# A four-layer graph network: normalisation in halves, score weights folded in a later stage, weight sums moved back, and a reordered lead-in and tail

### What is the reference?

```python
h = relu(layernorm(x)); x = x + L0(h, adj)   # x@W_seq, scores by a1/a2, softmax, @W_out + b_out, elu
h = relu(layernorm(x)); x = x + L1(h, adj)   # 8 heads W, a1, a2, softmax, elu, then relu(@W1+b1) .. @W4+b4
h = relu(layernorm(x)); x = x + L2(h, adj)
h = relu(layernorm(x)); x = x + L3(h, adj)

# L2
w_norm = (weight - mean(weight)) / std(weight, ddof=1)
weight_q = round(abs(clip(w_norm / wgt_alpha, -1, 1)) * 7) / 7 * sign(w_norm) * wgt_alpha
x = round(minimum(input / act_alpha, 1) * 15) / 15 * act_alpha
support = relu(x @ weight_q)
support_q = round(minimum(support / act_alpha2, 1) * 15) / 15 * act_alpha2
output = adj @ support_q
```

### What was edited?

In the first stage the normalisation of a chunk is cut in two (`norm_begin`: the statistics, up to the variance; `norm_end`: from the square root on), and these are issued in two successive tiles; the square root moves in ScalarE's program. The score weights of layer 1 are no longer made there with GpSimd and VectorE, but in the fused stage on VectorE, one half ahead of the loop and one behind tile 1. The sums over the weight of layer 2 move from steps 0 to 10 to steps 6 to 16 of the fused stage. In the joint stage the first four divisions go from GpSimd to VectorE, the mix is issued one tile further ahead, the scalars move behind the lead-in, both roundings go from GpSimd into VectorE's instruction behind them, and in the tail the product stands before the transpose of the next tile, with ScalarE's order to match.

```diff
 # prepare
-            pool.wait_ge(w1_in, 64)
-            for j in range(2):
-                if j:
-                    pool.wait_ge(w1_folded, j)
-                weighted(pool, w1_prod, k.w1, av1[:, j, :]).then_inc(w1_multiplied, 1)
...
-                if c + 1 < NC and s < 2:
-                    statistics(CH * (c + 1) + 2 * s)
-                    statistics(CH * (c + 1) + 2 * s + 1)
-                if c + 1 < NC and s == 1:
-                    norm(c + 1)
-                if t in (6, 10):
-                    j = (t - 6) // 4
-                    dve.wait_ge(w1_multiplied, j + 1)
-                    fold(dve, k.w1, k.heads[1], j, w1_prod).then_inc(w1_folded, 1)
+                if t == 0 or s == CH - 1 and c + 2 < NC:
+                    first = CH if t == 0 else CH * (c + 2)
+                    statistics(first)
+                    statistics(first + 1)
+                if s == 0 and c + 1 < NC:
+                    statistics(CH * (c + 1) + 2)
+                    statistics(CH * (c + 1) + 3)
+                    norm_begin(dve, k, c + 1, stats, stats_in, Chain(dve, ln, CHUNK_LN * (c + 1)))
+                if s == 1 and c + 1 < NC:
+                    norm_end(dve, k, c + 1, Chain(dve, ln, CHUNK_LN * (c + 1) + 1), sd_made)
...
+            root(0)
             for t in range(2):
                 normed(t)
             h_transposed(0)
             for t in range(NT):
                 straight(t)
+                if t % CH == 0 and t + CH < NT:
+                    root(t // CH + 1)
 # middle
+            for j in range(2):
+                sp.dma_start(av[:, j, :], k.a[1][j].unsqueeze(0).to_broadcast([P, D])).then_inc(av_in, 16)
...
-                if n in (1, 3):
-                    pe.wait_ge(wsum if n == 1 else wsq, 1)
-                    pe.matmul(psS[:, n // 2:n // 2 + 1], k.ones[:], st[:, n - 1:n], start=True, stop=True).then_inc(wtot, 1)
+                if n in (8, 12):
+                    j = (n - 8) // 4
+                    pe.wait_ge(wsq if j else wsum, 1)
+                    pe.matmul(psS[:, j:j + 1], k.ones[:], st[:, 2 * j:2 * j + 1], start=True, stop=True).then_inc(wtot, 1)
...
-                if n == 3:
+                if n == 10:
                     act.wait_ge(wsteps, 2)
                     act.activation(sq[:], wt, ACT.Square, accum_out=st[:, 2:3]).then_inc(wsq, 1)
-                if n == 8:
+                if n == 14:
                     act.wait_ge(wsteps, 3)
...
-            weight = {0: weight_sum, 2: weight_centred, 4: weight_variance, 8: weight_scaled, 9: weight_clipped, 10: weight_rounded}
+            weight = {6: weight_sum, 8: weight_centred, 12: weight_variance, 14: weight_scaled, 15: weight_clipped, 16: weight_rounded}
+
+            def score_weights(j):
+                weighted(dve, prod, k.w1, av[:, j, :]).then_inc(folded, 1)
+                dve.wait_ge(folded, 2 * j + 1)
+                fold(dve, k.w1, H, j, prod).then_inc(folded, 1)
+                dve.wait_ge(folded, 2 * j + 2)
 
             dve.reciprocal(k.den[:], k.den[:]).then_inc(inverted, 1)
+            dve.wait_ge(av_in, 32)
+            score_weights(0)
             dve.wait_ge(k.wout_in, 32)
             for n in range(LAST):
...
                     residual(n)
+                if n == 1:
+                    score_weights(1)
 # late
-            for g in range(-8, SLOTS):
-                if within(g + 8):
-                    divided(g + 8)
-                if within(g - 5):
-                    h_round(g - 5)
-                if within(g - 7):
-                    y_round(g - 7)
+            pool.wait_ge(a_made, OWN)
+            for t in range(OWN, NT):
+                divided(pool, t)
...
-                dve.tensor_scalar(xq[t % 2][:], h[t % CH][:], -MAGIC, None, ALU.add).then_inc(x_ready, 1)
+                dve.tensor_scalar(xq[t % 2][:], h[t % CH][:], MAGIC, -MAGIC, ALU.add, ALU.add).then_inc(x_ready, 1)
...
-                dve.tensor_scalar(k.Q[:, t, :], y[t % 2][:], -MAGIC, None, ALU.add).then_inc(q_made, 1)
+                dve.tensor_scalar(k.Q[:, t, :], y[t % 2][:], MAGIC, -MAGIC, ALU.add, ALU.add).then_inc(q_made, 1)
...
-            for g in range(-7, SLOTS):
+            for g in range(-8, SLOTS):
                 c, s = divmod(g, CH)
+                if g == 0:
+                    scalars()
...
-                if within(g + 7):
-                    mixed(g + 7)
+                if within(g + 8):
+                    if g + 8 < OWN:
+                        divided(dve, g + 8)
+                    mixed(g + 8)
...
+                if within(g - 7):
+                    rectified(g - 7)
                 if within(g - 6):
                     q_copied(g - 6)
-                if within(g - 7):
-                    rectified(g - 7)
...
+                if within(g - 7):
+                    product(g - 7)
                 if within(g - 6):
                     q_turn(g - 6)
-                if within(g - 7):
-                    product(g - 7)
```

More of the change, by code:

```diff
@@ L127, in prepare @@
         hT = [sb(f"hT0_{s}", [P, KT, P], F32) for s in range(3)]
-        w1_prod = k.wout
-        av1 = k.rc[:].rearrange("p t q h -> p (t q h)").rearrange("p (j n) -> p j n", j=2)
         ps_a = [pb(f"adj_ps{s}", [P, HALF, P]) for s in range(2)]
@@ L139, in prepare @@
             sem(f"s_{n}") for n in ("a8_made", "marked", "g_done", "e_taken", "g_taken", "adj_turned", "adj_taken"))
-        folded, w1_in, w1_multiplied, w1_folded, a_out = (sem(f"s_{n}") for n in ("folded", "w1_in", "w1_multiplied", "w1_folded", "a_out"))
+        folded, w1_in, a_out = (sem(f"s_{n}") for n in ("folded", "w1_in", "a_out"))
         stats, stats_in, ln, sd_made = (sem(f"s_{n}") for n in ("stats", "stats_in", "ln", "sd"))
@@ L163, in _ @@
                 sp.dma_start(k.w1[:, :, j, 0:HD], k.w[1][:, HD * j:HD * j + HD].rearrange("(k p) n -> p k n", p=P)).then_inc(w1_in, 16)
-            for j in range(2):
-                sp.dma_start(av1[:, j, :], k.a[1][j].unsqueeze(0).to_broadcast([P, D])).then_inc(w1_in, 16)
             for i, ap in enumerate((k.s_adj, k.s_wgt, k.s_act, k.s_act2)):
@@ L173, in _ @@
             sp.wait_ge(sc_in, 64)
+            sp.wait_ge(w1_in, 32)
             for s in range(3):
@@ L221, in transposed @@
                                          k.E[:, cols].unsqueeze(1).to_broadcast([P, HALF, P]), ALU.mult, ALU.add).then_inc(a_taken, 1)
-            def norm(c):
-                chunk_norm(dve, k, c, stats, stats_in, Chain(dve, ln, CHUNK_LN * c), sd_made)
             for t in range(CH):
                 statistics(t)
-            norm(0)
+            chunk_norm(dve, k, 0, stats, stats_in, Chain(dve, ln), sd_made)
             dve.wait_ge(wl_in, 64)
@@ L262, in root @@
                 act.activation(k.sd[:, cs], k.rv[:, cs], ACT.Sqrt).then_inc(sd_made, 1)
-                act.wait_ge(ln, CHUNK_LN * (c + 1))
             def normed(t):
-                if t % CH == 0:
-                    root(t // CH)
+                act.wait_ge(ln, CHUNK_LN * (t // CH + 1))
                 if t >= 2:
@@ L355, with norm_begin @@
 CHUNK_LN = 7
-def chunk_norm(dve, k, c, stats, stats_in, did, sd_made, scale=None):
+def norm_begin(dve, k, c, stats, stats_in, did):
     cs = slice(CH * c, CH * c + CH)
-    rs, nm = k.rstd[:, cs], k.nmr[:, cs]
     dve.wait_ge(stats, CH * c + CH)
@@ L368, in chunk_norm, with norm_end @@
     did(dve.tensor_scalar(k.rv[:, cs], k.mv[:, cs, 1], EPS, None, ALU.add))
+def norm_end(dve, k, c, did, sd_made, scale=None):
+    cs = slice(CH * c, CH * c + CH)
+    rs, nm = k.rstd[:, cs], k.nmr[:, cs]
     dve.wait_ge(sd_made, c + 1)
@@ L374, in chunk_norm @@
     did(dve.scalar_tensor_tensor(nm, k.mv[:, cs, 0], -1.0, rs, ALU.mult, ALU.mult))
+def chunk_norm(dve, k, c, stats, stats_in, did, sd_made, scale=None):
+    norm_begin(dve, k, c, stats, stats_in, did)
+    norm_end(dve, k, c, did, sd_made, scale)
 def weighted(eng, prod, w, a):
@@ L740, in middle @@
         wsum, wsq, wtot, wsteps, wroot = (sem(n) for n in ("w_sums", "w_squares", "w_totals", "w_steps", "w_root"))
+        av_in, folded = sem("w1_av_in"), sem("w1_folded")
         wt = k.abc[0][:]
         sq = sb("wt_squares", [P, KT * D], BF16)
+        av = sb("av1", [P, 2, D], F32)
+        prod = k.abc[1][:].rearrange("p (k n) -> p k n", k=KT)
         st = sb("wstat", [P, 8], F32)
@@ L812, in value @@
                         pe.wait_ge(v_taken, 2 * (t - 1) + s + 1)
+                    else:
+                        pe.wait_ge(folded, 2 * s + 2)
                     for f in range(KT):
@@ L1019, in late, with divided @@
             sem(f"m_{n}") for n in ("layer", "relu", "product", "x", "stats", "stats_in", "ln", "sd"))
-        s_sc, h_made, h_capped, h_rounded, x_ready, q_turned, qT_made, s_done, y_made, y_capped, y_rounded, q_made = (
-            sem(f"q_{n}") for n in ("scalars", "h", "h_capped", "h_rounded", "x", "turned", "qT", "support", "y", "y_capped", "y_rounded", "made"))
```

(41 more changed lines are left out.)

### What did one profiled run look like?

One profiled execution on the slowest core, in us unless ns is written; L12 is line 12 of the kernel. 1 busy time (PEld: TensorE's weight loads), 2 busy tenths in 40 slices (PEclk: granted clock), 3 DMA queues, 4 the chain that ended last, 5 costly groups with the idle time before them and its releaser, 6 DMA issues. The chain is left out here.

```text
span 1388.0 us, 42433 instructions
## 1 busy us (share of the span) xinstructions
PE 1265.2 (91%) x19442; PEld 985.6 (71%) x19442; DVE 950.1 (68%) x1250; ACT 815.2 (59%) x769; POOL 154.2 (11%) x155
## 2 busy tenths in 40 slices
PE   5785999999999987999599999995899699999998
PEld 4674999999999983667499999994454244444444
DVE  5776999999999965674699888874566576221111
ACT  4565999999999923554489998951574333000000
POOL 0110000000000003330000000004022353111100
PEclk9998999999999998999799999997899699999999
DMA  9753011111111001100101000104300000000111
GB/s 348 254 194 125 33 47 49 42 54 37 59 37 59 33 5 67 38 31 25 62 34 35 34 34 34 34 4 149 132 1 1 0 1 1 0 0 0 46 38 38
DMA packets 25529, 76.98 MB, mean 55 GB/s; under 512 B 2912, under 2 KB 5856, under 8 KB 20224
## 3 DMA queue, kind: packets, MB, share of 16 engines
q1 hardware_dynamic: 25360, 74.40, 15.0%
HBM read 61.61 MB, written 12.78 MB: 54 GB/s over the span
## 5 line engine op out<-in xcount | busy, mean ns | idle before, releaser
L558 ACT ACTIVATE neg<-abc,bc 128x2048 int8<-128x2048 f32 x282 | 536.5, 1988 | 5.8 <-PEq L417 5.8
L698 PE MATMUL att_ps<-pair,AT 128*128 128x66 f16 x4096 | 370.3, 192 | 12.9 <-DVE neg L615 12.6
L698 PEld LDWEIGHTS att_ps<-pair,AT 128*128 128x128 fp8e4 x4096 | 366.4, 98 | 15.8 <-issue 9.9
L700 PE MATMUL att_ps<-pair,neg 128*128 128x132 f16 x4096 | 370.7, 221 | 0.0
L700 PEld LDWEIGHTS att_ps<-pair,neg 128*128 128x128 fp8e4 x4096 | 367.8, 96 | 0.0
L694 PE MATMUL att_ps<-pair,pos 128*128 128x66 f16 x4096 | 263.0, 193 | 12.8 <-DVE pos L618 10.6
L694 PEld LDWEIGHTS att_ps<-pair,pos 128*128 128x128 fp8e3 (+1 forms) x4096 | 261.1, 97 | 14.3 <-issue 12.9
L694 PE MATMUL att_ps<-pair,neg 128*128 128x66 f16 x4096 | 262.8, 194 | 0.5 <-issue 0.5
L694 PEld LDWEIGHTS att_ps<-pair,neg 128*128 128x128 fp8e3 (+1 forms) x4096 | 261.3, 98 | 0.7 <-issue 0.7
L615 DVE TENSOR_TENSOR neg<-neg,AT 128x2048 int32<-128x2048 int32 (+1 forms) x104 | 220.5, 2121 | 0.3
L605 DVE TENSOR_SCALAR neg<-abc,bc 128x2048 uint8<-128x2048 f32 x102 | 129.3, 1280 | 0.0
(11 more groups left out here) (209 smaller groups left out, 1533.6 us busy)
## 6 DMA issues: line engine op xcount, KB each, us to landing
abc<-a_dram SPq DMA_DIRECT2D x24, 1024.0 KB, 4.7
abc<-in_adj SPq DMA_DIRECT2D x8, 1024.0 KB, 7.9
stage<-in_adj SPq DMA_DIRECT2D x8, 1024.0 KB, 5.6
X<-in_x SPq DMA_DIRECT2D x4, 1024.0 KB, 14.9
a_dram<-a SPq DMA_DIRECT2D x16, 256.0 KB, 5.6
x_dram<-x1b SPq DMA_DIRECT2D x16, 256.0 KB, 2.0
X<-x_dram SPq DMA_DIRECT2D x4, 1024.0 KB, 10.2
S<-a_dram SPq DMA_DIRECT2D x4, 1024.0 KB, 14.3
```

Of the source, the lines that this page charges most:

```text
L558: last = act.activation(neg[:, c, :].bitcast(I8), abc[h % 2][:], ACT.Sign, bias=k.bc[:, 0, c, h:h + 1])
L698: pe.matmul(ps[:, bank, o:o + 2 * W], k.AT8[:, c, cols].bitcast(FP8), pair[b][:, c, 0].rearrange("p l w -> p (l w)"), start=first, stop=la ...
L700: last = pe.matmul(ps[:, bank, o:o + 4 * W], neg[:, c, cols].bitcast(FP8), pair[b][:, c, 1:3].rearrange("p s l w -> p (s l w)"), start=Fal ...
```

### How long did it take before?

| what | before |
|---|---|
| median of three runs | 1385.3 us (1381.98 to 1385.67) |
| the profiled execution, its own time | 1389.93 us, span 1388.0 us |
| TensorE (PE) busy, share of the span | 1265.2 us, 91% |
| VectorE (DVE) busy | 950.1 us, 68% |
| ScalarE (ACT) busy | 815.2 us, 59% |
| GpSimd (POOL) busy | 154.2 us, 11% |
| PE busy in the stretch 20 to 40 us, 40 to 60 us | 15.58 us, 17.83 us |
| PE busy in 520 to 540 us, 540 to 560 us, 560 to 580 us | 15.53 us, 15.74 us, 20.00 us |
| PE busy in 960 to 980 us, 980 to 1000 us, 1080 to 1100 us | 7.37 us, 18.45 us, 13.21 us |
| granted clock in the last three | 0.50, 0.98, 0.50 |

### What was expected?

It took TensorE's stalls in the three touched stages as the bound: 8 + 4 + 8 + 5 = 25 us gained, 23 of them kept, giving 1362 us with a range of 1350 to 1374 us.

### Faster or slower?

The kernel now needs 1.4% less time.

The changed kernel takes 1364.2 us (median; 1362.5 to 1366.8) against 1385.5 us: a ratio of 0.9856, 95% interval 0.9831 to 0.9881, 21 us less. Its profiled execution took 1366.82 us with a span of 1365.0 us.

The account below looks back on a forecast made before the run.

Parts of the forecast that it names:

- 8 us for the first stage: First stage: 8 of TensorE's 11.5 us of waits for masks and for the tile before one go.
- 4 for the fused: Fused stage: the weight sums' waits of 2.5 and 4.3 us go, score folds on VectorE cost some; net 4 us.
- 13 for the joint stage: Joint stage: 8 us from the start of its tiles and 5 us from its end, in the sum.
- the normalisation no longer holds VectorE: First stage: split into two halves, the normalisation stops holding VectorE while ScalarE makes the square root.
- of 11.5 us of waits 8 are gained, one of them by the fold's leaving: First stage: TensorE waits 7.8 us for masks, 3.7 for a tile; 8 us go, one wait with the second score fold.
- the 3.5 us set aside for ScalarE being held: First stage: only 8 of 11.5 us counted, since the square root may now hold ScalarE a little.
- The wait that the forecast gave to VectorE's second score fold: First stage: one of TensorE's waits, blamed on the second score fold, was to leave with that fold.
- the two waits that leave: Fused stage: TensorE's waits for the weight's sums, 2.5 and 4.3 us, were to fall away.
- The tail: Joint stage's end: a tile goes from 3.96 to about 3.2 us, 4 us over six tiles; rounding without GpSimd 1 more.
- The lead-in: Joint stage's start: earlier mix and first divisions on VectorE gain about 7 us, scalars moved out 1 more.
- 2.2 us a tile over four tiles: Joint stage's start: tiles follow each other by 2.2 us instead of 3.9, about 7 us over four tiles.
- The rival: Each stage's start: VectorE becomes the later engine and TensorE waits, about 1392 us; chance of slower 0.03.

### Why was the prediction right in its sum, and wrong in its terms?

The time forecast, 1362 us (1350 to 1374), met 1364.2 us. Its terms, 8 us for the first stage, 4 for the fused and 13 for the joint stage, were 15.1, about 0 and 8.5 us in the two profiled executions. The errors cancelled, and it was luck that the sum came out so close.

**The main cause of the gain is the first stage**: 15.1 of the 23.0 us between the two profiled executions. VectorE made a chunk's normalisation in one piece and waited up to 3.2 us in it for ScalarE's square root, which stood late in ScalarE's program; in the second chunk a multiply on GpSimd held it for 4.2 us more. The mask of the next tile is written behind the normalisation in VectorE's program, so TensorE waited 11.5 us in all (1.5 of them at a mask that GpSimd's second multiply held for 2.0 us), and did part of the work behind two of the gaps at the lower of its two clock levels. With the kernel before changed in this normalisation alone, the last transpose of the stage started 13.5 us earlier in the trace and the kernel took 1376.3 us in place of 1385.5 (the profiled execution of the kernel before was 4.4 us slower than its median, so that traces show about 4 us more than times). From the kernel with the joint stage alone changed, 1379.1 us, to the whole change it is 14.9 us, and the fused stage gives none of them.

- *Forecast: the normalisation no longer holds VectorE.* Right, but not because it was cut in halves. With the halves issued one behind the other in the changed kernel, and the square root left at its new, earlier place, the kernel took 1364.4 us, as good as with the cut, and VectorE's waits for the root were 1.4 us in place of 9.7. The order of ScalarE's program is what freed VectorE. The statistics, issued earlier, go with it; they weren't tried apart, nor was the new order without the cut tried while GpSimd still multiplied.
- *Forecast: of 11.5 us of waits 8 are gained, one of them by the fold's leaving.* This step failed, in size: 15.1 us. Nearly all of the waits left (0.5 us remains), the 3.5 us set aside for ScalarE being held were not lost, and the forecast had no term for the clock: the 20 us windows from 40 and from 80 us on were granted 0.86 and 0.91 before and 1.00 after. The waits account for about 11 us, and the other 4 are work that runs at the upper level now: TensorE's busy time up to the last transpose fell from 95.5 to 91.3 us. The wait that the forecast gave to VectorE's second score fold was GpSimd's: the mask instruction itself took 2.00 us in place of 0.28 beside the multiply.
- *What the forecast did not see: GpSimd inside VectorE's chain.* An instruction of 0.17 us took 4.38 us beside GpSimd's multiply for the score weights and ended with it. With both multiplies and the folds behind them moved out, and the normalisation as it was, the stage was 7.6 us shorter in the trace (the kernel 2.3 us by the medians, 1383.2 against 1385.5, the fused stage giving back 1.7). The 7.6 and the 13.5 us overlap, since the earlier square root also takes that instruction out of the multiply's way: with the normalisation moved and the multiplies still there, it ran at 29.28 us, before the multiply began at 34.12. No VectorE instruction beside the first multiply was stretched, and a mask that took 2.02 us beside the second kept TensorE waiting no longer. The page "SBUF — State Buffer" of the Trainium skill, section "SBUF: two separate sides", has it that VectorE and GpSimd share a pair of ports which one instruction holds to its end; the 4.38 us agree with that.

**The fused stage: 4 us forecast, none measured.** The step that failed was pricing the two waits that leave (2.5 and 4.3 us) as gain, less a little. Moving the sums is worth 4.6 us: with them put back alone, the changed kernel took 1368.8 us, and TensorE waited 8.8 and 3.0 us for them. But this only pays for what the score folds cost here, where the forecast took off 2.8 us (2.5 + 4.3 - 4): with the folds in it and the sums at their old place the stage took 147.3 us, against 142.4 or 142.5 without the folds, so they cost 4.8 us. The fold behind tile 1 keeps VectorE busy from 522.9 to 528.2 us, and TensorE waits 4.3 us for the tile behind it. And the sums give back at the end: the clipping (1.85 us) stands ahead of the last chunk's normalisation in VectorE's program, and TensorE waits 1.9 us for that chunk's first tile. Four traces with this stage's new code give 142.6 to 144.3 us, three with the old code 142.4 or 142.5.

**The joint stage: 13 us forecast, 8.5 in the change's trace, 10.5 with this stage changed alone.** Two more traces that hold the same code for this stage, with another stage altered, give 10.5 and 10.6 us as well. In these three the middle of the stage takes 84.5 or 84.6 us (84.7 before, 86.0 in the change's trace), and the part from the first product with the adjacency on 285.6 or 285.7 us (285.5 before, 287.3 in the change's trace): the ledger's -1.3 and -1.8 us are a difference between executions of the same code, not the change's doing (with all divisions on VectorE the two parts took 85.9 and 287.4 us). The tail was right: 3.96 us a tile became 3.15, against 3.2 forecast, and the tail gained 3.8 us against 5 (4.4 or 4.5 us in the three other traces). The lead-in gained 6.0 us against 8. The step that failed there was 2.2 us a tile over four tiles: two steps took 2.0 us, but from the fifth tile on GpSimd divides again, VectorE's two other instructions for a tile, the mix and the encode, take 1.5 us in place of 0.75 and 0.69, and the next steps took 3.9 and 2.9. With all divisions on VectorE every step took 2.0 us, and the first encoder product came 2.8 us sooner behind the first transpose. What that is worth to the whole kernel is not shown: 1362.4 against 1364.2 us, with intervals that overlap.

**The rival**, that VectorE becomes the later engine at the start of each stage and the kernel ends at 1392 us, came true in the fused stage alone, where it cost what the stage would have gained.

Left open: why executions of one kernel spread by up to 9 us (1381.2 to 1390.4 for the kernel before), and in which stage. The traces show the same code at either clock level in places. With all divisions on VectorE the four products of a tile in the tail took 1.04 us together at first and 1.89 at the end; in the change they took 1.89 from the first tile of that stretch on.

### What carries over to other kernels?

When an engine waits in the middle of its program for a small result of another, look first at where that result stands in the other's program: moving one instruction forward (here together with the statistics that it needs) gained what a cut into halves was meant to gain. Price GpSimd work by the VectorE instructions it runs beside, above all those of a chain that others wait for. And what is moved out of a stage is not free in the next: the folds cost the fused stage 4.8 us, all that moving the sums was worth.

### What did the runs show of the hardware that was not expected?

- A VectorE instruction on 128x4 elements took 4.38 us in one trace and 4.52 us in another beside a GpSimd multiply of 4.5 us, and 0.17 us without one. Copies and scaled additions that read TensorE's results took the usual 0.28 and 1.2 us each beside such a multiply.
- GpSimd's short divisions (about 1.36 us each, back to back) made each VectorE mix take 1.5 us in place of 0.75, and the encode 1.52 in place of 0.69.
- A gap of 2 us in TensorE's work can cost more than its length, and need not: in the kernel before, behind one of 2.01 us that ended at 92.9 us, 16 transposes took 1.68 us in place of 1.06 and 16 products 4.50 in place of 3.83; behind another of 2.01 us, which ended at 67.5 us, they took 1.06 and 3.83. What makes the difference was not tried.
